# Layer 2's convolution as minimal filtering over pairs of columns, and layer 0's block copies on ScalarE

### Which function is being tuned?

```python
x = x + _L0_conv_ref(_gn(x), ...)   # one bilinear sample at a learned offset, then 3x3
x = x + _L1_conv_ref(_gn(x), ...)   # deformable 3x3 convolution
x = x + _L2_conv_ref(_gn(x), L2_conv_weight, L2_conv_bias, L2_conv_r_matrix)
x = x + _L3_conv_ref(_gn(x), ...)   # strip attention and two gates

def _L2_conv_ref(x, weight, bias, r_matrix):
    TAU, C, ITAU = 0.5, 0.7, 0.5
    mask = TAU > r_matrix
    imask = r_matrix > TAU
    w = C * sign(weight * imask) + ITAU * (weight + C * TAU * sign(weight * mask))
    y = conv_general_dilated(x, w, (1, 1), ((1, 1), (1, 1)), NCHW)
    return y + bias[None, :, None, None]
```

### What was edited?

Outputs are computed in pairs of neighbouring columns. For each image VectorE writes four planes of half the width, `planes[s]`: with d0 to d3 the four input columns of a pair, d1+d2, d2-d1, d0-d2 and d3-d1. The weights are transformed once: the middle tap of each row becomes (left+middle+right)/2 and `w2b` is (left-middle+right)/2. A quarter q (half an image) has two parts. The middle part is three products with the sum plane and three with the difference plane, 256 columns each; the outer part is three with each of the other planes. So a pass has 48 products of 256 columns. Each part has its own PSUM bank, used again in the next quarter. VectorE joins them: `fold` adds the plus half, bias and residual to both columns and then adds and subtracts the minus half; `residual2` adds the outer part. The near steps stand between the products at new places, and the copies of the transposed blocks go from VectorE to ScalarE. The second plane buffer lies in samp, the first in strip8.

```diff
--- before.py
+++ after.py
@@ -198,6 +200,9 @@
         strip12 = [sb(f"strip12{s}", [C, STRIPS, PW, BC]) for s in range(2)]
         strip8 = sb("strip8", [C, STRIPS * SIDES, PW, QB])
+        planes = [t.rearrange("p (v r c) -> p v r c", v=4, r=H + 2) for t in (
+            strip8[:].rearrange("p j r c -> p (j r c)")[:, 0:4 * (H + 2) * (W // 2)],
+            samp[:].rearrange("p k n -> p (k n)")[:, 0:4 * (H + 2) * (W // 2)])]
         xQ = xq[:].rearrange("p e n -> p (e n)").rearrange("p (t a e c) -> p t a e c", t=TILES, a=SIDES, e=PAIRS)
         taps = samp[:].rearrange("p k n -> p (k n)").rearrange("p (h g k r c) -> p h g k r c", h=2, g=QUADS, k=K9, c=W)
...
@@ -521,8 +530,6 @@
                         if (h, k) in between:
                             between[h, k]()
                         last = mm(dst[:, h, :], wgt[:, k, :], rhs(h, k), start=(k == 0), stop=(k == K9 - 1))
-                    if wgt is w2:
-                        last.then_inc(conv2_ready.sem, 1)
                 if wgt is w1:
                     last.then_inc(conv_ready.sem, 1)
...
@@ -650,6 +657,22 @@
                                   start=(s == 0), stop=(s == 1), skip_group_check=True)
                 last.then_inc(rows_product.sem, 1)
+            def quarter(i, q, part, between={}):
+                v, h = planes[q // 2], q % 2
+                pe.wait_ge(planes_ready.sem, planes_ready.at(i, 2 * (q // 2) + part + 1))
+                if q:
+                    before = (folded, added2)[part]
+                    pe.wait_ge(before.sem, before.at(i, q))
+                for n in range(6):
+                    if n in between:
+                        between[n]()
+                    m, k = n // 3, n % 3
+                    wgt = ((w2[:, 3 * k + 1, :], w2b[:, k, :]), (w2[:, 3 * k, :], w2[:, 3 * k + 2, :]))[part][m]
+                    last = mm(psO[1][:, 1 - part, QUARTER * m:QUARTER * m + QUARTER], wgt,
+                              v[:, 2 * part + m, 16 * h + k:16 * h + k + 16, :], start=(k == 0), stop=(k == 2))
+                last.then_inc((middle_ready, outer_ready)[part].sem, 1)
             def start_far(j):
                 pe.wait_ge(far_input.sem, far_input.at(j, 1))
...
@@ -693,22 +707,27 @@
                     pe.wait_ge(sampled.sem, sampled.at(j, 2 * TILES))
                     for each in (n_blkp, n_Gp, n_smp):
                         pe.sem_inc(each.sem, 2 * TILES)
-                    conv2(1)
+                    if i is not None:
+                        for q in (2, 3):
+                            for part in range(2):
+                                quarter(i, q, part)
                 with pe.Else():
                     if i is None:
                         for s in range(2):
                             for n in range(TILES + 1):
                                 near0(j, s, n)
                     else:
-                        conv2(0, {(1, k): lambda k=k: near0(j, 0, k - 2) for k in range(2, K9)}, (1,))
-                        near0(j, 0, TILES - 1)
+                        quarter(i, 1, 0)
+                        quarter(i, 1, 1, {3: lambda: near0(j, 0, 0), 5: lambda: near0(j, 0, 1)})
                         pe.wait_ge(added.sem, added.at(i, 4))
-                        near0(j, 0, TILES)
-                        hooks = {(0, 2): third_mean}
-                        for n, hk in enumerate(((0, 3), (0, 5), (0, 7), (1, 0), (1, 2), (1, 4), (1, 6), (1, 8))):
-                            hooks[hk] = lambda n=n: near0(j, 1, n)
-                        conv2(1, hooks)
+                        steps = [(0, n) for n in range(2, TILES + 1)] + [(1, n) for n in range(TILES)]
+                        hooks = {}
+                        for at, (s, n) in zip([m for m in range(24) if m % 3], steps):
+                            hooks[at] = lambda s=s, n=n: near0(j, s, n)
+                        hooks[12] = third_mean
+                        for m in range(0, 24, 6):
+                            quarter(i, 2 + m // 12, m // 6 % 2, {n: hooks[m + n] for n in range(6) if m + n in hooks})
                         near0(j, 1, TILES)
                     pe.sem_inc(xT_product.sem, 2)
...
@@ -816,16 +835,17 @@
                         conv(psO[0], w1, samples, hooks)
-                pe.wait_ge(xn_ready.sem, xn_ready.at(i, nth("L2A", order)))
-                conv(psO[1], w2, window(xn[0]), {(0, 5): lambda: group_mean(i, "L2B", order)}, (0,))
+                quarter(i, 0, 0)
+                quarter(i, 0, 1, {2: lambda: group_mean(i, "L2B", order)})
                 if more:
                     layer0(i + 1, i)
                 else:
-                    conv(psO[1], w2, window(xn[0]), halves=(1,))
-                    pe.wait_ge(xn_ready.sem, xn_ready.at(i, nth("L2B", order)))
-                    pe.wait_ge(added2.sem, added2.at(i, 2))
-                    conv(psO[1], w2, window(xn[1]), {(0, 6): lambda: group_mean(i, "L3A", order)})
+                    for q in (1, 2):
+                        for part in range(2):
+                            quarter(i, q, part)
+                    group_mean(i, "L3A", order)
+                    for part in range(2):
+                        quarter(i, 3, part)
                 def fill(first, last):
                     for n in range(first, last) if more else ():
...
@@ -1053,8 +1073,14 @@
                         act.wait_ge(Gd_ready.sem, Gd_ready.at(j, TILES * (s + 1)))
                         image(s)
                     act.sem_inc(n_G.sem, 2 * TILES)
+                    act.sem_inc(n_blk.sem, 2 * TILES)
                 with act.Else():
                     for o in range(2 * TILES):
+                        act.wait_ge(n_blkp.sem, n_blkp.at(j, o + 1))
+                        if o >= 2:
+                            act.wait_ge(n_smp.sem, n_smp.at(j, o - 1))
+                        copy(xblk[o % 2][:].rearrange("p h c -> p (h c)"), psT[0:BLK, 1, 0:2 * C]).then_inc(n_blk.sem, 1)
                         act.wait_ge(n_Gp.sem, n_Gp.at(j, o + 1))
                         if o >= 2:
...
@@ -1252,7 +1278,22 @@
                 dve.wait_ge(prep_dve, 3)
                 v_.tensor_tensor(t2, t2, sgn, ALU.mult).then_inc(prep_dve, 1)
                 dve.wait_ge(prep_dve, 4)
-                v_.scalar_tensor_tensor(f2, f2, 0.5, t2, ALU.mult, ALU.add).then_inc(weights_ready, 1)
+                v_.scalar_tensor_tensor(f2, f2, 0.5, t2, ALU.mult, ALU.add).then_inc(prep_dve, 1)
+                dve.wait_ge(prep_dve, 5)
+                by_row = w2[:].rearrange("p (a b) o -> p a b o", b=3)
+                left, middle, right = (by_row[:, :, b, :] for b in range(3))
+                v_.tensor_tensor(w2b[:], left, right, ALU.add).then_inc(prep_dve, 1)
+                dve.wait_ge(prep_dve, 6)
+                v_.tensor_scalar(w2b[:], w2b[:], 0.5, None, ALU.mult).then_inc(prep_dve, 1)
+                v_.tensor_scalar(middle, middle, 0.5, None, ALU.mult).then_inc(prep_dve, 1)
+                dve.wait_ge(prep_dve, 8)
+                half_middle = samp[:].rearrange("p a b -> p (a b)")[:, 0:3 * C].rearrange("p (a o) -> p a o", o=C)
+                v_.tensor_copy(half_middle, middle).then_inc(prep_dve, 1)
+                dve.wait_ge(prep_dve, 9)
+                v_.tensor_tensor(middle, w2b[:], half_middle, ALU.add).then_inc(prep_dve, 1)
+                dve.wait_ge(prep_dve, 10)
+                v_.tensor_tensor(w2b[:], w2b[:], half_middle, ALU.subtract).then_inc(weights_ready, 1)
             def half_stats(own, name, h):
...
@@ -1434,15 +1466,46 @@
                     .then_inc(added.sem, 1)
                 dve.wait_ge(added.sem, added.at(j, s + 1))
-            def residual2(i, s, h):
-                dve.wait_ge(conv2_ready.sem, conv2_ready.at(i, 2 * s + h + 1))
-                if s == 0 and h == 0:
+            def transform(i, s, part, order):
+                if part == 0:
+                    dve.wait_ge(xn_ready.sem, xn_ready.at(i, nth(("L2A", "L2B")[s], order)))
+                pairs = xn[s][:, PAD - 1:PAD + H + 1, PAD - 1:PAD + W + 1].rearrange("p r (c t) -> p r c t", t=2)
+                d = [pairs[:, :, n // 2:n // 2 + W // 2, n % 2] for n in range(4)]
+                v = planes[s]
+                if part == 0:
+                    v_.tensor_tensor(v[:, 0], d[1], d[2], ALU.add)
+                    v_.tensor_tensor(v[:, 1], d[2], d[1], ALU.subtract).then_inc(planes_ready.sem, 1)
+                else:
+                    v_.tensor_tensor(v[:, 2], d[0], d[2], ALU.subtract)
+                    v_.tensor_tensor(v[:, 3], d[3], d[1], ALU.subtract).then_inc(planes_ready.sem, 1)
+            def half_of(t, q):
+                return t[q // 2][:, HALF * (q % 2):HALF * (q % 2) + HALF].rearrange("p (c t) -> p c t", t=2)
+            def fold(i, q):
+                dve.wait_ge(middle_ready.sem, middle_ready.at(i, q + 1))
+                if q == 0:
                     dve.wait_ge(yout_free.sem, yout_free.at(i, 0))
-                half = slice(HALF * h, HALF * h + HALF)
```

(98 more changed lines are left out.)

### What does the profiler show before the change?

One profiled execution on the slowest core, in us unless ns is written; L12 is line 12 of the kernel. 1 busy time (PEld: TensorE's weight loads), 2 busy tenths in 40 slices (PEclk: granted clock), 3 DMA queues, 4 the chain that ended last, 5 costly groups with the idle time before them and its releaser, 6 DMA issues.

```text
span 1636.9 us, 21568 instructions
## 1 busy us (share of the span) xinstructions
PE 1531.8 (94%) x7252; PEld 818.0 (50%) x7252; DVE 1094.7 (67%) x2107; ACT 686.6 (42%) x1098; POOL 50.2 (3%) x76
## 2 busy tenths in 40 slices
PE   2879999999999999999999999999999999999975
PEld 1537553565436554465534755355543655347421
DVE  4358449964599457984489835995569845897256
ACT  2226325562345514454254622565144542456132
POOL 2000000000000000000000000000000000000000
PEclk8889999999999999999999999999999999999987
DMA  3000000100001000000001000010000100000000
GB/s 123 2 26 2 7 1 0 53 2 7 1 0 53 8 2 1 29 25 8 1 0 53 2 8 1 1 53 8 2 1 2 51 7 2 1 27 2 0 1 26
DMA packets 7951, 24.34 MB, mean 15 GB/s; under 512 B 1664, under 2 KB 2368, under 8 KB 7792
## 3 DMA queue, kind: packets, MB, share of 16 engines
q1 hardware_dynamic: 7792, 22.40, 3.7%
HBM read 12.13 MB, written 8.39 MB: 13 GB/s over the span
## 4 chain that ended last, share of the span: by engine, by line
PE 71%; DVE 14%; issue 7%; ACT 6%; POOL 1%; SPq 0%; DVEq 0%; DMA 0%; POOLq 0%; ACTq 0%
PE psO L523 16%; PE psN L523 15%; PE psN L861 11%; PE psO L727 8%; PE psN L727 5%; PE psO L583 4%; ACT samp L943 4%; PE psN L634 3%; DVE samp L1730 3%; PE psN L565 2%; PE psN L571 2%; PE psN L601 2%; DVE pool_v L1424 1%; PE psM L507 1%; DVE GQt L1642 1%
## 5 line engine op out<-in xcount | busy, mean ns | idle before, releaser
L523 PE MATMUL psN<-xn,w 128*128 128x512 f32 x576 | 277.2, 604 | 0.9 <-DVE yout L1444 0.9
L523 PE MATMUL psO<-samp,w 128*128 128x512 f32 x576 | 270.2, 604 | 0.0
L1155 ACT ACTIVATE samp<-psN,vec 128x512 f32<-128x512 f32 x160 | 110.0, 687 | 112.4 <-PE psN L861 112.4
L523 PEld LDWEIGHTS psO<-samp,w 128*128 128x128 f32 x576 | 101.2, 191 | 95.4 <-issue 88.4
L943 ACT ACTIVATE samp<-psN 128x576 f32<-128x576 f32 x192 | 117.3, 664 | 64.6 <-PE psN L634 62.4
L1351 DVE COPY xblk<-psN 120x256 f32<-120x256 f32 x128 | 54.3, 425 | 129.3 <-PE psN L565 129.2
L523 PEld LDWEIGHTS psN<-xn,w 128*128 128x128 f32 x576 | 98.9, 190 | 81.7 <-issue 81.5
L943 ACT ACTIVATE G<-psN 120x256 f32<-120x256 f32 x128 | 49.1, 383 | 215.6 <-PE psN L571 215.6
L634 PE MATMUL psN<-GQt,xq 64*128 64x144 f32 x1536 | 127.3, 303 | 11.6 <-ACT samp L943 5.9
L727 PE MATMUL psN<-img,w 128*128 128x512 f32 x288 | 133.4, 609 | 0.0
L727 PE MATMUL psO<-img,w 128*128 128x512 f32 x288 | 133.0, 603 | 0.0
(11 more groups left out here) (157 smaller groups left out, 2223.3 us busy)
## 6 DMA issues: line engine op xcount, KB each, us to landing
xin<-in_x SPq DMA_DIRECT2D x16, 512.0 KB, 3.7
out<-yout SPq DMA_DIRECT2D x16, 512.0 KB, 2.6
pool_v<-rows SPq DMA_DIRECT2D x72, 25.5 KB
w<-in_w SPq DMA_DIRECT2D x2, 576.0 KB, 5.5
samp<-in_r SPq DMA_DIRECT2D x1, 576.0 KB, 6.7
tab<-in_tab SPq DMA_DIRECT2D x1, 513.0 KB, 5.2
kh_w<-in_kh SPq DMA_DIRECT2D x1, 320.0 KB, 5.7
kv_w<-in_kv SPq DMA_DIRECT2D x1, 320.0 KB, 5.9
```

What stands on the lines that cost most here:

```text
L523: last = mm(dst[:, h, :], wgt[:, k, :], rhs(h, k), start=(k == 0), stop=(k == K9 - 1))
L1155: nc.scalar.activation(out, bank(m)[0:out.shape[0]], fn, **kw).then_inc(l3_act.sem, 1)
```

### What were the times without the change?

| what | us |
| --- | --- |
| time, median of 3 runs (1637.88 to 1639.02) | 1638.04 |
| profiled execution, its own time | 1638.72 |
| its span in the trace | 1636.9 |
| TensorE matmul busy (94%) | 1531.8 |
| VectorE busy (67%) | 1094.7 |
| ScalarE busy (42%) | 686.6 |
| layer 2's products, line 523 into psN | 277.2 |
| block copies, line 1351, 128 of them | 54.3 |

### Faster or slower?

The kernel now needs 4.1% less time.

The kernel after the change took 1570.08 us (median of four runs, 1569.90 to 1573.99) against 1638.53 us before (median of four). The ratio is 0.9588, with a 95% interval of 0.9577 to 0.9600. The kernel is 4.1% faster, by 68.5 us. The profiled execution took 1570.11 us, its span is 1568.3 us.

What follows compares the result with a forecast made beforehand. The prediction took TensorE to bound the inner passes. Seven passes gaining 7 us each (49 us), about 2 us kept in the last, less about 3 us at the start, gave 48 us less: 1590 us, between 1564 and 1613.

Steps and rivals of the forecast that it cites:

- TensorE sets the time of the stretch: Inner passes, layer 2 with layer 0's near steps: TensorE sets the time, busy 22.64 of 22.70 us and 23.94 of 24.00.
- cost is linear in columns, and 10.5 us a pass go: Layer 2 on TensorE: 256 columns take 0.44 us, so 21.1 us a pass in place of 31.7.
- VectorE's order costs 3.5 us in each inner pass: Inner passes: TensorE stalls of 1.9, 1.1 and 0.5 us behind VectorE's work cut the gain from 10.5 to 7 us.
- The wait for the residual of quarter 0: Outer part of quarter 1 on TensorE: waits about 1.9 us for a residual behind fold, affine and hats.
- The wait of quarter 2 for the fold of quarter 1: Quarter 2 on TensorE: waits about 1.1 us for a fold behind products and a plane transform.
- nothing else waits: Inner passes on TensorE: beyond the two named stalls, only 0.5 us for small ones.
- the last pass keeps only 2 us: Last pass: no near steps to hide VectorE behind, so it keeps about 2 us of gain.
- the weight preparation costs 3 us: Start of the kernel: longer weight preparation adds about 3 us.
- The way to a slower kernel: Each of a pass's eight quarter parts: uncovered TensorE-VectorE round trip, some 1.5 us, total about 1653 us; slower given 0.04.

### Why was the prediction right, and where it missed?

The main cause of the 68.5 us is the number of columns that TensorE multiplies in layer 2, 12288 a pass in place of 18432. With three of nine products issued again in every part, and all else as after the change, the kernel took 1638.07 us, which is the time before.

**That TensorE sets the time of the stretch.** Right. It was busy 46.7 of 46.8 us. Moving the block copies alone took 5.3 us of VectorE's work out of the stretch and left the kernel at 1638.97 us.

**That cost is linear in columns, and 10.5 us a pass go.** Right. Products of 256 columns start 0.44 us apart where those of 512 started 0.88 us apart, and TensorE's busy time in a stretch fell by 10.8 us. The forecast took the linearity from transposes and products of 128 columns; it held for the new shape too, weight loads included. The Trainium skill, page "TensorE: Matmul & The Clock Gate", section "Back-to-back issue gap", makes the spacing of a single isolated matmul a term per column and a small constant, but gives about 81 ns at 128 columns and 131 ns at 512 for a stream of weight loads and matmuls. This trace agrees with the first and not with the second: its stream takes 0.11, 0.22 and 0.44 us a record at 128, 256 and 512 columns, and the measurement decides.

**That VectorE's order costs 3.5 us in each inner pass.** This is the term of the sum that was mis-sized. The mean stretch is 38.0 us long and TensorE's undisturbed work in it is 35.9, so 2.1 us are lost, and only part of that to VectorE's order: about 0.5 us on the mean are waits for VectorE, 1.2 us the branch and 0.4 us the lower clock (both below). With the branch moved behind more products VectorE's order costs 1.0 to 1.4 us in every pass. The wait for the residual of quarter 0 was forecast at 1.9 us and measured at 1.0 to 1.2 in the three passes that have it. The wait of quarter 2 for the fold of quarter 1, forecast at 1.1 us, shrank to 0.1 us: the fold ended at 569.80 + 0.41 = 570.21 us, and TensorE started the product at 570.36, 0.53 us after the one before it and not 0.44 (VectorE, then TensorE, of the kernel after):

```profile
569.80 0.41 DVE L1497 TENSOR_TENSOR yout<-yout,psN 128x256 f32<-128x256 f32 x1
```

```profile
569.83 0.60 PE L672 MATMUL psN<-strip,w 128*128 128x256 f32 x2
570.36 0.67 PE L672 MATMUL psN<-samp,w 128*128 128x256 f32 x2
```

This wait comes when the block copies are put back on VectorE, at 1.58 us, and that kernel took 1590.93 us, close to the 1590 us that was forecast for the change, which is in part luck, since other terms missed too. The forecast had taken the copies off VectorE in the sum of busy time, but was too careful with the order.

**That nothing else waits.** Missed. In four of seven passes TensorE stood 1.8 to 2.3 us at the branch, and in two of them its clock then fell to half for a while, which made those stretches 39.5 and 39.6 us long. Before the change no stretch has this idle time. The likely reason is that more product time was queued ahead of the branch: the last wait ahead of it, for the norm's mean, sat five products of 0.88 us into quarter 0's half, with four more (3.5 us) behind it; now 1.7 us of products stand behind it. With 2.6 us more of products put ahead of the branch, the seven stretches came to 36.8 to 37.2 us. The Trainium skill, page "Runtime: NRT & Kernel Launch", section "Instruction fetch mechanics", says that a taken branch whose target isn't in the instruction memory has to wait for a fetch. The trace agrees in place, with 1.8 to 2.3 us, and in which passes it strikes: an instruction packet of 16 KB starts at 8.1 to 8.6 us in exactly the four. That the fetch itself is what TensorE waits for, no run here shows.

**That the last pass keeps only 2 us.** Probably too low: the profiled execution kept 5.2 us (98.6 against 103.8). The size is uncertain by some 3 us: two variants whose last pass has the same code took 99.0 us (block copies back on VectorE) and 101.7 us (more products ahead of the branch) in it, and the kernel before with only the block copies moved took 106.0. In its layer 2 stretch TensorE was busy 9.2 us less (32.6 to 23.4) and idle 3.4 us more (3.1 to 6.5), the longest wait being 3.3 us of quarter 3 for the fold of quarter 2, which stands behind the norm's affine. A little of it came back after the stretch.

**That the weight preparation costs 3 us.** Wrong: the kernel reached its first stretch only 0.3 us later. The preparation did lengthen VectorE's work by about 3.1 us, into time in which VectorE waited for the offsets anyway. The timelines of VectorE show it, of before and then of after:

```profile
36.49 0.24 DVE L1366 TENSOR_TENSOR om_start<-psM,offb 128x48 f32<-128x48 f32 x1 [9.60 <-PE psM L507]
```

```profile
36.68 0.24 DVE L1398 TENSOR_TENSOR om_start<-psM,offb 128x48 f32<-128x48 f32 x1 [6.39 <-PE psM L516]
```

**The sum.** Forecast: 49 us inner, 2 last, 3 lost. Measured: 63.6 inner (61.6 in the stretches and 2.0 between them), 5.2 last, 0.3 lost. The direction and the mechanism held, the time of 1570 us lies in the range of 1564 to 1613, and it lies 20 us under the forecast. About 16 of these are costs that were put too high (10 in the seven stretches, 3 in the last pass, 3 in the weight preparation); the rest are gains that were not forecast, 2.7 us more of TensorE's work gone from the stretches and 2.0 us between them. The way to a slower kernel, a round trip at each part that nothing covers, did not come: of eight parts of an inner pass one waits for VectorE, or none where TensorE stood at the branch.

### What carries over to other kernels?

Where one engine is busy without a gap, price the work that leaves it at full and then walk the other engines through the new, shorter order, since what had slack may lose it: moving the 16 block copies of a pass from VectorE to ScalarE was worth 0 us on the long stretch and 20.9 us on the short one. Place what is waited for in order ahead of what itself waits. And leave enough queued work in front of a branch on data: with the products behind the last wait ahead of it halved (3.5 to 1.7 us), four of seven passes stood still there for about 2 us, and with 2.6 us more of products none did.

### What did the runs show of the hardware?

- Float32 products of 256 columns with weights loaded for each record ran at the same rate per column as those of 512 (0.44 and 0.88 us, two records each); twice as many weight loads per column cost nothing. PEld was busy 31.8 of the 37.1 us.
- A branch on a loaded flag can hold TensorE for 1.8 to 2.3 us, in some copies of the same code and not in others: 2.02, 2.34, 1.82 and 2.17 us in four passes, nothing in three. With the block copies back on VectorE the same four passes stood still (1.85 to 2.37 us). In both it is the passes in which a second 16 KB instruction packet starts 8.1 to 8.6 us into the stretch.
- After two of these waits, of 2.02 and 2.17 us, the granted clock fell to the lower of its two levels and six records took 2.86 and 2.90 us in place of 1.53; after one of 2.34 us it stayed at 1.00. With those copies back on VectorE it fell after 2.20 and 2.37 us and not after 1.85 and 2.00. Such a wait can thus cost about 1.5 us more in the products behind it, or nothing, and its length alone doesn't tell which.
